# Spreading per-channel factors by transposes, with new order tables, in a one-core decoder layer

## What was changed

The helper spread issues a transpose of the repeated column in place of the fp32 product with the identity. The tables CHAIN, FFN and STEPS are replaced whole; they hold the same pieces, but for "warm", which goes from 51 entries to 20. The last tick goes from 256 to 224.

```diff
         CHAIN = {
-            "proj": (73, 136, 159, 196),
+            "proj": (61, 113, 146, 177),
...
-            "spread1": (102, 149, 170, 208),
+            "spread1": (86, 126, 155, 185),
...
-            "turn2": (151, 191, 225, 250),
+            "turn2": (141, 170, 196, 216),
...
         FFN = {
-            "gate": ((154, 157, 161, 165), (195, 197, 200, 203), (229, 232, 235, 237)),
+            "gate": ((144, 147, 151, 154), (178, 180, 183, 186), (201, 204, 206, 209)),
...
-            "down_lin": ((182, 186, 187, 188), (219, 222, 224, 226), (251, 253, 254, 255)),
+            "down_lin": ((169, 173, 174, 175), (197, 198, 199, 200), (221, 222, 223, 224)),
...
         STEPS = {
...
-            "warm": (25, 32, 34, 35, 42, 43, 44, 47, 48, 53, 54, 61, 62, 67, 68, 76, 77, 79, 80, 81, 86, 87, 88, 91, 97, 123, 126, 127, 131, 132, 167, 192, 199, 204, 205, 211, 215, 217, 218, 221, 228, 230, 231, 234, 241, 243, 244, 246, 247, 248, 252),
+            "warm": (21, 38, 47, 48, 58, 65, 68, 73, 81, 87, 90, 91, 149, 202, 208, 212, 213, 217, 219, 220),
...
-            "pv": (50, 55, 64, 69, 83, 92, 99, 109, 121, 133, 147, 150, 164, 177, 185, 193),
+            "pv": (42, 44, 53, 56, 70, 77, 84, 88, 110, 115, 124, 134, 137, 143, 165, 171),
...
             def spread(dst, column):
 
-                return nc.tensor.matmul(dst, column.broadcast_to([P, P]), ident[:], start=True, stop=True)
+                return nc.tensor.transpose(dst, column.broadcast_to([P, P]), ident[:])
```

More of the change, by code:

```diff
@@ L224, in postln_decoder_layer @@
         CHAIN = {
-            "proj": (73, 136, 159, 196),
[L226 to L232, removed]
-            "spread1": (102, 149, 170, 208),
-            "scale1": (43, 80, 96, 123),
-            "qscale1": (44, 82, 101, 125),
-            "wrow1": (106, 155, 180, 214),
@@ L237, in postln_decoder_layer @@
[L237 to L267, removed]
-            "turn2": (151, 191, 225, 250),
-            "x2_hi": (83, 116, 140, 155),
-            "x2_lo": (81, 109, 133, 145),
+            "proj": (61, 113, 146, 177),
+            "stat1": (31, 64, 93, 117),
@@ new lines, in postln_decoder_layer @@
+            "pow1": (7, 23, 36, 51),
+            "apply1": (41, 73, 95, 120),
+            "turn1": (74, 121, 152, 181),
+            "amax1": (35, 70, 96, 120),
+            "root1": (12, 26, 38, 53),
+            "fact1": (40, 72, 97, 121),
+            "spread1": (86, 126, 155, 185),
+            "scale1": (42, 74, 98, 122),
+            "qscale1": (45, 76, 100, 123),
+            "wrow1": (93, 133, 162, 189),
+            "round1": (54, 83, 107, 129),
+            "xround1": (17, 29, 39, 54),
@@ new lines, in postln_decoder_layer @@
+            "quant1": (58, 85, 112, 132),
+            "wcopy1": (57, 84, 110, 131),
+            "qturn1": (100, 135, 168, 191),
+            "qcopy1": (62, 87, 116, 133),
+            "up": (106, 140, 172, 193),
+            "hid": (56, 83, 110, 129),
+            "hid_up": (61, 86, 108, 130),
+            "silu": (69, 92, 118, 137),
+            "act": (63, 87, 111, 131),
+            "turn_act": (114, 145, 176, 195),
+            "amax2": (65, 89, 114, 133),
+            "root2": (24, 34, 49, 61),
@@ new lines, in postln_decoder_layer @@
+            "fact2": (68, 91, 116, 136),
+            "spread2": (120, 148, 179, 203),
+            "scale2": (69, 94, 118, 137),
+            "qscale2": (71, 95, 119, 138),
+            "wrow2": (127, 153, 182, 205),
+            "round2": (78, 98, 122, 144),
+            "xround2": (27, 37, 52, 63),
+            "quant2": (80, 99, 123, 145),
+            "wcopy2": (79, 100, 124, 143),
+            "qturn2": (130, 157, 184, 207),
+            "qcopy2": (82, 103, 126, 147),
+            "down": (132, 159, 187, 210),
@@ L271, in postln_decoder_layer @@
+            "pre": (77, 101, 124, 139),
+            "pre_add": (30, 40, 55, 64),
+            "stat2": (80, 103, 126, 141),
+            "pow2": (32, 42, 56, 65),
+            "apply2": (89, 113, 134, 151),
+            "turn2": (141, 170, 196, 216),
+            "x2_hi": (91, 117, 140, 154),
+            "x2_lo": (84, 109, 134, 145),
         }
         FFN = {
-            "gate": ((154, 157, 161, 165), (195, 197, 200, 203), (229, 232, 235, 237)),
-            "gate_copy": ((85, 89, 93, 96), (120, 121, 123, 124), (141, 143, 144, 148)),
@@ L275, in postln_decoder_layer @@
[L275 to L279, removed]
-            "down_lin": ((182, 186, 187, 188), (219, 222, 224, 226), (251, 253, 254, 255)),
-            "residual": ((108,), (134,), (146,)),
@@ L282, in postln_decoder_layer @@
-            "pow3": ((48,), (61,), (70,)),
-            "apply3": ((118,), (142,), (156,)),
+            "gate": ((144, 147, 151, 154), (178, 180, 183, 186), (201, 204, 206, 209)),
+            "gate_copy": ((93, 94, 96, 101), (119, 121, 125, 127), (141, 142, 146, 148)),
+            "gate_silu": ((102,), (128,), ()),
+            "up_lin": ((156, 160, 163, 166), (188, 190, 192, 194), (211, 214, 215, 218)),
+            "hidden": ((99, 102, 104, 105), (125, 127, 128, 132), (140, 142, 143, 144)),
@@ L284, in postln_decoder_layer @@
+            "split_hi": ((105, 108, 111, 114), (130, 135, 136, 138), (149, 150, 152, 153)),
+            "split_lo": ((41, 44, 45, 46), (57, 58, 59, 60), (66, 67, 68, 69)),
+            "down_lin": ((169, 173, 174, 175), (197, 198, 199, 200), (221, 222, 223, 224)),
+            "residual": ((115,), (135,), (146,)),
+            "pow3": ((50,), (62,), (70,)),
+            "apply3": ((139,), (155,), (156,)),
         }
         STEPS = {
-            "score": (6, 10, 15, 18, 20, 24, 27, 31, 38, 41, 46, 51, 56, 60, 65, 70, 71, 75, 84, 89, 94, 98, 101, 104, 108, 114, 116, 128, 140, 144, 148, 152),
@@ L287, in postln_decoder_layer @@
-            "turned": (40, 45, 49, 52, 57, 59, 63, 66, 74, 78, 82, 85, 93, 96, 100, 103, 105, 107, 115, 120, 135, 138, 142, 146, 153, 156, 163, 173, 175, 181, 184, 189),
-            "warm": (25, 32, 34, 35, 42, 43, 44, 47, 48, 53, 54, 61, 62, 67, 68, 76, 77, 79, 80, 81, 86, 87, 88, 91, 97, 123, 126, 127, 131, 132, 167, 192, 199, 204, 205, 211, 215, 217, 218, 221, 228, 230, 231, 234, 241, 243, 244, 246, 247, 248, 252),
-            "max": (0, 2, 4, 6, 7, 8, 10, 12, 15, 17, 18, 20, 22, 24, 26, 28, 30, 32, 34, 35, 38, 39, 42, 45, 47, 49, 59, 63, 71, 74, 79, 84),
@@ L290, in postln_decoder_layer @@
[L290 to L293, removed]
-            "pv": (50, 55, 64, 69, 83, 92, 99, 109, 121, 133, 147, 150, 164, 177, 185, 193),
-            "merge": (19, 21, 25, 27, 33, 37, 46, 48, 56, 69, 78, 83, 89, 103, 106, 110),
@@ L296, in postln_decoder_layer @@
[L296 to L303, removed]
+            "score": (10, 16, 20, 23, 28, 30, 32, 36, 40, 43, 46, 50, 52, 55, 57, 60, 62, 66, 71, 76, 80, 82, 92, 97, 101, 107, 112, 117, 122, 128, 138, 142),
@@ new lines, in postln_decoder_layer @@
+            "turned": (33, 35, 37, 41, 45, 49, 51, 54, 64, 67, 69, 72, 75, 78, 83, 85, 89, 96, 104, 111, 116, 118, 123, 125, 129, 131, 136, 139, 158, 161, 164, 167),
+            "warm": (21, 38, 47, 48, 58, 65, 68, 73, 81, 87, 90, 91, 149, 202, 208, 212, 213, 217, 219, 220),
+            "max": (3, 6, 7, 9, 10, 11, 13, 15, 16, 18, 20, 21, 22, 24, 26, 29, 30, 32, 34, 36, 38, 39, 46, 49, 53, 57, 60, 67, 73, 78, 82, 90),
+            "exp": (27, 28, 29, 32, 33, 34, 35, 36, 39, 40, 42, 44, 46, 47, 50, 51, 52, 61, 66, 71, 72, 74, 76, 77, 81, 86, 88, 90, 104, 106, 109, 115),
@@ new lines, in postln_decoder_layer @@
+            "turn": (27, 39, 59, 63, 79, 105, 119, 150),
+            "shift_copy": (22, 30, 37, 38, 48, 65, 75, 97),
+            "shift_place": (6, 9, 13, 16, 18, 21, 23, 26),
+            "pv": (42, 44, 53, 56, 70, 77, 84, 88, 110, 115, 124, 134, 137, 143, 165, 171),
+            "merge": (17, 19, 23, 25, 33, 37, 41, 43, 62, 66, 75, 79, 81, 92, 106, 107),
+            "pair": (0, 1, 2, 4, 13, 15, 18, 19, 22, 25, 31, 33, 35, 43, 47, 48),
+            "heads": (27, 28, 44, 50, 85, 88, 112, 113),
@@ L304, in postln_decoder_layer @@
+            "maxima": (1, 4),
+            "qk": (4, 7, 13, 15, 18, 25),
+            "v": (2, 31, 34),
+            "hi_term": (6, 11, 15, 18, 24, 26),
+            "lo_term": (0, 2, 5, 8, 12, 14),
+            "v_copy": (1, 5, 25, 31),
             "x_split": (0,),
[L305 to L308, removed]
+            "place": (0, 1, 3, 5, 6, 8, 9, 11, 12, 14, 17, 19, 22, 24, 26, 29),
@@ L309, in postln_decoder_layer @@
+            "place_copy": (2, 3, 4, 7, 8, 9, 10, 12, 13, 14, 16, 17, 19, 20, 21, 23),
+            "stack_load": (11, 14, 17, 22),
+            "chunk_write": (4, 5, 7, 8),
             "cols_load": (0,),
[L310 to L313, removed]
+            "rows_load": (1,),
+            "side_load": (2, 3, 24, 25),
+            "w2_load": (10,),
+            "w1_load": (12, 15, 19, 20),
```

## What the kernel has to compute

```python
def _smooth_quant_linear(x, w):
    s = sqrt(max(amax_x, EPS) / max(amax_w, EPS))      # one factor per channel
    xs, ws = x / s, w * s
    x_scale = max(max(abs(xs), axis=-1), EPS) / QMAX   # one per token
    w_scale = max(max(abs(ws), axis=-1), EPS) / QMAX   # one per output channel
    x_q, w_q = round(xs / x_scale), round(ws / w_scale)
    return x_q @ w_q.T * x_scale * w_scale.T
...
x = _layernorm(x + attention(x))                       # 16 heads of 16
x = _layernorm(x + experts(x, side, ctx))              # two _smooth_quant_linear, silu(gate) * up between
x = _layernorm(x + ffn(x))                             # silu(W1 x) * (W3 x), Hadamard, W2
```

## The kernel as it stood

| | |
|---|---|
| median of 3 runs | 236.28 us (235.12 to 236.93) |
| profiled execution, its own time | 235.01 us |
| its span | 233.2 us |
| PE busy (matmul) | 213.9 us, 92% |
| PE weight loads busy | 183.0 us, 78% |
| DVE busy | 142.0 us, 61% |
| ACT busy | 130.4 us, 56% |
| POOL busy | 86.7 us, 37% |

### Profiler output for the unedited kernel

How to read it: one execution, slowest core, us unless ns; L and a number is a source line. 1 busy time by engine, 2 the same in 40 slices (tenths; PEclk the granted TensorE clock), 3 DMA queues, 4 the chain that set the end, 5 groups by cost and what they waited for, 6 DMA issues and landing times.

```text
span 233.2 us, 4620 instructions
## 1 busy us (share of the span) xinstructions
PE 213.9 (92%) x1804; PEld 183.0 (78%) x1804; DVE 142.0 (61%) x313; ACT 130.4 (56%) x201; POOL 86.7 (37%) x107
## 2 busy tenths in 40 slices
PE   7899989998799779899789999999999999999992
PEld 7799969766577456576478887879989998999992
DVE  0725669656677785897982695474694732413534
ACT  4586445446047768868566988594656154312320
POOL 5740000001599888243521247422267031921001
PEclk9999999999999797999999999999999999999998
DMA  6910182407996346102000002010000010000101
GB/s 200 357 42 0 60 261 93 185 25 164 274 206 208 63 134 122 67 0 72 7 1 8 0 6 65 1 48 0 3 0 0 4 45 0 3 0 3 45 0 45
DMA packets 13189, 16.41 MB, mean 70 GB/s; under 512 B 1136, under 2 KB 10864, under 8 KB 13168
## 3 DMA queue, kind: packets, MB, share of 16 engines
q1 hardware_dynamic: 12624, 15.60, 23.9%
q10 hardware_dynamic: 544, 0.52, 0.7%
HBM read 12.71 MB, written 3.15 MB: 68 GB/s over the span
## 4 chain that ended last, share of the span: by engine, by line
PE 80%; DVE 11%; ACT 4%; issue 2%; DMA 2%; POOL 1%; POOLq 0%; DVEq 0%
PE ffn_ps L1045 18%; PE pv_ps L1147 10%; PE ffn_ps L1203 8%; PE pv_ps L1162 7%; PE mlp_ps L1045 6%; PE score_ps L1088 4%; PE turned_ps L1088 4%; PE mlp_ps L1187 4%; PE mlp_ps L1237 3%; PE mlp_ps L1182 3%; DVE shift L894 3%; PE turned_ps L1045 2%; PE score_ps L1203 2%; PE ffn_ps L1136 2%; PE turned_ps L1136 2%
## 5 line engine op out<-in xcount | busy, mean ns | idle before, releaser
L894 DVE TENSOR_REDUCE shift<-score_ps 128x4 f32<-128x1024 f32 x32 | 38.8, 1211 | 19.6 <-PE score_ps L1088 19.6
L658 ACT ACTIVATE probs<-turned_ps 128x1024 f32<-128x1024 f32 x32 | 32.7, 1023 | 16.9 <-PE turned_ps L1088 14.8
L1045 PE MATMUL ffn_ps<-x2t_hi,w_hi 128*128 128x256 f32 x100 | 30.4, 304 | 1.7 <-DVE x2t_lo L970 0.8
L1147 PE MATMUL pv_ps<-ident 128*128 128x128 f32 x204 | 29.4, 283 | 0.3 <-DVE o_turn L903 0.2
L1045 PE MATMUL ffn_ps<-x2t_hi,w_lo 128*128 128x256 f32 x100 | 27.9, 279 | 0.0
L1045 PE MATMUL ffn_ps<-x2t_lo,w_hi 128*128 128x256 f32 x100 | 27.9, 279 | 0.0
L1147 PEld LDWEIGHTS pv_ps<-ident 128*128 128x128 f32 x204 | 25.5, 193 | 2.1 <-issue 0.9
L540 POOL TENSOR_TENSOR o_pair<-o_turn,o_rec 128x128 f32<-128x128 f32 x16 | 6.4, 402 | 52.4 <-DVE o_rec L905 52.4
L475 POOL TENSOR_TENSOR rstd<-vareps,minus_half 128x2 f32<-128x2 f32 (+1 forms) x13 | 8.8, 675 | 45.6 <-DVE vareps L839 30.0
L1045 PEld LDWEIGHTS ffn_ps<-x2t_hi,w_hi 128*128 128x128 f32 x100 | 18.8, 188 | 4.2 <-issue 1.8
L558 POOL TENSOR_TENSOR hid_lo<-hidden,hid_hi 128x512 fp32r<-128x512 f32 x12 | 15.4, 1287 | 14.4 <-ACT hid_hi L747 14.4
(11 more groups left out here) (174 smaller groups left out, 552.3 us busy)
## 6 DMA issues: line engine op xcount, KB each, us to landing
qk_scratch<-terms SPq DMA_DIRECT2D x4, 512.0 KB, 3.1
stack<-qk_scratch SPq DMA_DIRECT2D x16, 128.0 KB, 3.9
w_raw<-in_w_gate_up SPq DMA_DIRECT2D x4, 512.0 KB, 5.7
side_t<-in_side_cols SPq DMA_DIRECT2D x1, 1024.0 KB, 8.2
x_tok<-in_x_rows SPq DMA_DIRECT2D x1, 1024.0 KB, 6.1
stack<-qk_scratch SPq DMA_DIRECT2D x16, 64.0 KB, 3.6
w_raw<-in_w_down SPq DMA_DIRECT2D x1, 1024.0 KB, 5.6
side_sb<-in_side_rows SPq DMA_DIRECT2D x4, 256.0 KB, 4.2
```

The lines of the kernel that those rows point to most:

```text
L658: nc.scalar.activation(probs[:, n % RING], turned_ps[:].rearrange("p (i n) -> p i n", i=2), ACT.Exp, scale=SCALE).then_inc(exp_done, 1)
L894: nc.vector.tensor_reduce(out=shift[:, c % 2].rearrange("p t (i r) -> p i t r", r=ROW)[:, :, :, DATA + g], in_=score_ps[:].rearrange("p (h ...
L1045: last = nc.tensor.matmul(dst, w, m, start=(i == 0), stop=(i == n - 1))
L1147: nc.tensor.matmul(pv_ps[:, S:S + P], ident[:], ident[:], start=True, stop=True)
```

## On the chip

The kernel now needs 4.8% less time.

The kernel after takes 224.64 us (median of 4 runs, 224.3 to 225.47) against 236.18 us before, a ratio of 0.952 with a 95% interval of 0.9474 to 0.9565. The profiled execution took 224.74 us with a span of 222.9 us. Medians in this document hold every run; ratios leave out slow ones, those more than 1.5% above the fastest of the same kernel.

What follows compares the result with a forecast made beforehand. The prediction took TensorE's queue to bound the kernel. The spreads' 4.5 us and late fillers' 5.4 us, less 1 us, with nothing from the early 8.6 us, made 9 us off, giving 227 us, range 217 to 236.

Steps and rivals of the forecast that it cites:

- PE work taken away "should come off the end unless a dependency takes its place": In the later half, with PE busy 19.79 of 20 us, removed PE time was claimed to shorten the kernel.
- The late fillers' 5.4 us: 12 fillers removed behind the last batch's projection, 0.45 us each: 5.4 us, counted nearly whole.
- The spreads' 4.5 us: 40 spreads, ten a batch, each falling from 0.22 to 0.11 us: 4.5 us less, counted nearly whole.
- The early part: 19 fillers removed ahead of the last batch's projection: 8.6 us of PE, of which nothing was counted as gain.
- The way to a slower time, through the clock: Without fillers PE idles, granted clock falls through 40 to 160 us, costing 15.6 us: 240 us; slower by over 1% 0.13.

## Looking back

### Why the total was right and its parts were not

**The cause of the outcome.** The new order of the engines' queues is the cause of most of the gain. The old order with the transposes and with only 20 fillers, that is with the same pieces as after, took 233.81 us; after took 224.64 us. The order is therefore worth 9.2 of the 11.5 us by the medians and 8.5 us by the ratios to before (0.9878 and 0.952, whose intervals lie apart); the transposes and the thinner fillers gave the other 2.5 us or so. The new order does more of attention's work ahead of the first feed-forward block, in a start where PE had idle time: with the old order PE was busy 96.98 us of the first 117.95, with the new one 98.84 of 116.02. By this and by the new order behind it, the stretch from the first block's first product to the third's went from 65.0 to 59.4 us, at a granted clock of 1.00 in both kernels.

The two halves of the order do not add up. The new order up to the first block with the old one behind it took 231.3 us. It had issued as many PE records by then as after (862 and 863), yet took 113.6 us from there where after took 106.9; those 6.7 us are the order behind that point. The old order up to the first block with the new one behind it took 238.9 us: from there it needed 107.0 us, as after did, but eight pieces that the new order does earlier had to run in a row ahead of that point, most of them at a granted clock of 0.56, and the start took 128.89 us. Which of the moved pieces brings the 6.7 us was not tested.

**PE work taken away "should come off the end unless a dependency takes its place": failed.** The chain of waits put 80% on PE, and PE was busy 19.79 of 20 us from 160 to 180 us, which the forecast took for the later half. Yet when the transposes went in and 31 fillers came out of the old order, PE was busy 15.1 us less and the span lost 2.5 us. Dependencies took the place of most of it. The fillers made PE look full: they stood where PE would have waited, and a chain that walks back through an engine's queue counts them like work. The Trainium skill, "Perfetto Trace Analysis", section "Identifying the Most-Contended Engine", warns that matmul busy share is not a good measure of how close one is to the roofline, because pipelined instructions look smaller in the trace. In this case the share misled in another way, by dummy work: 92% busy, with 14 us of fillers that could go for 1.2 us.

**The late fillers' 5.4 us, "nearly whole": failed.** This is the step of the sum that broke most plainly. Going from 51 fillers to 20 in the old order, with the transposes in both, took the median from 235.03 to 233.81 us, 1.2 us for all 31. By profile the stages of the second and third block, which hold the 12 late ones, lost 0.7 and 0.5 us. These stages are a chain, product, copy or multiply, next product, in one PSUM tile, and the fillers stood in its waits: without them PE's waits for ScalarE's copy of the gate and for VectorE's product rose from 0.9 and 0.6 to 2.3 and 2.1 us.

**The spreads' 4.5 us: right as work, too large as time in the old order.** A spread's cost did halve, from 0.22 to 0.11 us, and PE's busy time fell by 4.5 us (213.9 to 209.4) when only the transposes were put in; the time fell by 1.3 us. In the new order they were worth 2.2 to 3.7 us, by putting the products back (228.38 us). On the direction the Trainium skill, "Perfetto Trace Analysis", section "Transposes", says to use a transpose rather than a standard matmul for a logical transpose; the 4.5 us of PE time agree.

**The early part, counted as nothing "since the order there is redrawn": failed.** It was counted as the place where fillers turn into waits, and nothing in the runs speaks against that for the fillers. But the order was given no value of its own, neither there nor later, and it was worth about 9 us. So 4.5 and 5.4 less 1, nearly 9 us, of which the runs in the old order gave 2.5, stood in for a gain of like size from elsewhere, and 227 us lay close to 224.64 us by that accident.

**The way to a slower time, through the clock: not in the new order, but real.** After ran at a mean granted clock of 0.982 to 0.992, no lower than before (median 0.976). In the old order, thinning the fillers alone brought the median down to 0.963, and the runs of that one kernel went from 234.14 us at 0.977 to 237.59 us at 0.953, about 1.4 us for each 0.01. So a filler in the old order did buy something, and part of what was saved by removing it was paid back there. By that slope, an estimate, about 3 of the 9 us of the order are its better clock (0.964 to 0.986 by the medians) rather than shorter chains. The clock is not all of it: the new order up to the first block with the old one behind it took 230.15 and 230.02 us at 0.997 and 0.999, a clock no lower than after's in any run, and was still at least 5.4 us slower than after's median.

### What to carry to other kernels

Before counting dummy work on the critical engine as a gain, subtract it from the chain and ask what would stand in its place: the busy share of a queue that holds fillers says little about its limit. When an order is redrawn, cut both traces at the same pieces of work, not at fixed times, and look at which piece moved to which stage; a schedule's gain can need both of its halves: here one half alone gave 2.5 of 9.2 us, and the other alone cost 5.1. A total that comes out right proves none of its terms.

### What the runs showed of the hardware

With the fillers thinned and nothing else changed, the time of one and the same kernel moved by 3.5 us with the mean granted clock (234.14 us at 0.977, 237.59 us at 0.953). That is less than if TensorE's lower level held up the whole kernel while it lasted: a mean of 0.024 less is 0.048 of the time at 1.2 instead of 2.4 GHz, some 11 us of which half, near 6 us, would be lost if PE alone set the pace there (an estimate from these two executions).

In before, in after and in the run with the old order, transposes and 20 fillers, the falls ahead of the last block lie between 60 and 110 us. There PE waits on attention's maxima and exponentials: ahead of the first block, 4.5 us for VectorE's maxima and 5.8 us for ScalarE's exponentials in the old order, 1.4 and 5.9 us in the new. The old order fell to 0.83 from 60 to 70 us with PE 8.10 us busy, while the new start with the old rest kept 1.00 from 70 to 80 us with PE 7.48 us busy; but the first of these is 46 records and the second 90, so their busy times do not compare like work. Why the old start loses the clock there was not settled.

For 40 spreads as transposes instead of products, in the old order, the granted clock did not fall: its median over the runs was 0.978 against 0.976.
